# Fused combine and project stage: separate signals for queries and keys/values, and a shorter pipeline (11 tiles instead of 17)

### Which function is being tuned?

```python
# end of _L0_gnn_ref
y3 = jax.nn.relu(jnp.concatenate([x, p3], axis=1) @ Wm3.T + bm3)
x = _layernorm(y3 + x, ln3_g, ln3_b)
...
# reference: residual, norm and relu between the layers
x = x + _L0_gnn_ref(h, src, dst, ...)
h = jnp.maximum(_layernorm(x, axis=-1), 0.0)
# start of _L1_gnn_ref
q = (h @ Wq + bq).reshape(n, HD, HEADS) * scaling
k = (h @ Wk + bk).reshape(n, HD, HEADS)
v = (h @ Wv + bv).reshape(n, HD, HEADS)
```

### Which lines change?

The semaphores `c_both` and `c_sent` are split in two pairs, one for the queries and one for keys with values. `both` waits for and signals each half apart. VectorE's `emit` becomes `emit_kv`, which stands first in a turn, one tile later than `emit_q`, which stands last. The delays of the stages are cut on every engine: `both` from 17 to 11, the emission of keys and values from 18 to 12, the scatter of the queries from 19 to 13. No operation on data is added or dropped.

```diff
@@ -1636,8 +1636,8 @@
             y, cur, qo = (G[b][:, 0:UN, :] for b in (2, 1, 0))
             h, xT = (x[:, :].rearrange("p (n f) -> p n f", f=D) for x in sort.full)
             AT = W // D
-            c_stat2, c_sd2, c_norm2, c_h2, c_turned, c_xT, c_both, c_sent = (
-                sem("fused_" + n) for n in ("stat", "sd", "norm", "h", "turned", "xT", "both", "sent"))
+            c_stat2, c_sd2, c_norm2, c_h2, c_turned, c_xT, c_q, c_kv, c_q_sent, c_kv_sent = (
+                sem("fused_" + n) for n in ("stat", "sd", "norm", "h", "turned", "xT", "q", "kv", "q_sent", "kv_sent"))
             with scope() as st, block() as blk:
                 hT, o, pool = (ring(st, n) for n in ("hT", "o", "pool"))
                 okv = U[:, 0:2 * UN, :].rearrange("p (u k) f -> p u (k f)", k=2)
@@ -1664,9 +1664,9 @@
 
                     def by_rank(i, u):
                         t = i * UN + u
-                        g.wait_ge(c_sent, t + 1)
+                        g.wait_ge(c_q_sent, t + 1)
                         g.indirect_dma_start(qtab, bass.IndirectOffsetOnAxis(rank_ix[:, t:t + 1], 0), qo[:, u, :], None).then_inc(s_put[u], 16)
-                    staged(g, NT, UN, [(0, gather), (19, by_rank)])
+                    staged(g, NT, UN, [(0, gather), (13, by_rank)])
                     for u in range(UN):
                         g.wait_ge(s_put[u], (NT // UN) * 16)
 
@@ -1712,17 +1712,19 @@
                         v.scalar_tensor_tensor(out=nmr[:, t:t + 1], in0=mv2[:, u, 0:1], scalar=-1.0, in1=rstd[:, t:t + 1],
                                                op0=ALU.mult, op1=ALU.mult).then_inc(c_norm2, 1)
 
-                    def emit(i, u):
-                        t = i * UN + u
-                        v.wait_ge(c_both, t + 1)
+                    def emit_kv(i, u):
+                        v.wait_ge(c_kv, i * UN + u + 1)
                         v.wait_ge(s_st[u].sem, s_st[u].base + i * 16)
+                        v.tensor_tensor(okv[:, u, 0:2 * D], to_kv, v_kv[:, :], ALU.add).then_inc(c_kv_sent, 1)
+
+                    def emit_q(i, u):
+                        v.wait_ge(c_q, i * UN + u + 1)
                         if i:
                             v.wait_ge(s_put[u], i * 16)
-                        v.tensor_tensor(okv[:, u, 0:2 * D], to_kv, v_kv[:, :], ALU.add)
                         v.scalar_tensor_tensor(out=qo[:, u, :], in0=to_q, scalar=float(HD) ** -0.5, in1=v_q[:, :], op0=ALU.mult,
-                                               op1=ALU.add).then_inc(c_sent, 1)
-                    staged(v, NT, UN, [(18, emit), (5, join), (6, stats_y), (8, recip), (10, scale), (11, stats_x), (13, recip_x),
-                                       (NT + 12, lambda i, u: beside(v), 1)])
+                                               op1=ALU.add).then_inc(c_q_sent, 1)
+                    staged(v, NT, UN, [(12, emit_kv), (4, join), (5, stats_y), (6, recip), (7, scale), (8, stats_x), (9, recip_x),
+                                       (NT + 8, lambda i, u: beside(v), 1), (11, emit_q)])
 
                 @blk.scalar
                 def _(a):
@@ -1754,9 +1756,9 @@
                         t = i * UN + u
                         a.wait_ge(c_turned, t + 1)
                         if t >= AT:
-                            a.wait_ge(c_both, t - AT + 1)
+                            a.wait_ge(c_kv, t - AT + 1)
                         a.activation(xT[:, t % AT, :], turned_x(t), ACT.Copy).then_inc(c_xT, 1)
-                    staged(a, NT, UN, [(3, evac), (7, sqrt), (9, normal), (12, sqrt_x), (14, relu), (16, evac_x)])
+                    staged(a, NT, UN, [(2, evac), (5, sqrt), (6, normal), (8, sqrt_x), (9, relu), (10, evac_x)])
 
                 @blk.tensor
                 def _(pe):
@@ -1790,13 +1792,13 @@
                     def both(i, u):
                         t = i * UN + u
                         pe.wait_ge(c_xT, t + 1)
-                        if t:
-                            pe.wait_ge(c_sent, t)
-                        for place, wide_w in ((to_q, w_q), (to_kv, w_kv)):
+                        for place, wide_w, sent, done in ((to_q, w_q, c_q_sent, c_q), (to_kv, w_kv, c_kv_sent, c_kv)):
+                            if t:
+                                pe.wait_ge(sent, t)
                             for k in range(KC):
                                 m = pe.matmul(place, xT[:, t % AT, k * P:(k + 1) * P], wide_w[:, k, :], start=(k == 0), stop=(k == KC - 1))
-                        m.then_inc(c_both, 1)
-                    staged(pe, NT, UN, [(2, turn), (4, multiply), (15, turn_x), (17, both)])
+                            m.then_inc(done, 1)
+                    staged(pe, NT, UN, [(2, turn), (3, multiply), (10, turn_x), (11, both)])
 
                 @blk.sync
                 def _(sp):
@@ -1805,9 +1807,9 @@
                         sp.dma_start(cur[:, u, :], tab_t[bass.ds(i * UN + u, 1), :, :].rearrange("a p f -> p (a f)")).then_inc(s_cur[u].sem, 16)
 
                     def store(i, u):
-                        sp.wait_ge(c_sent, i * UN + u + 1)
+                        sp.wait_ge(c_kv_sent, i * UN + u + 1)
                         sp.dma_start(kvtab_t[bass.ds(i * UN + u, 1), :, :].rearrange("a p f -> p (a f)"), okv[:, u, :]).then_inc(s_st[u].sem, 16)
-                    staged(sp, NT, UN, [(0, load), (18, store)])
+                    staged(sp, NT, UN, [(0, load), (12, store)])
                     for u in range(UN):
                         sp.wait_ge(s_st[u].sem, s_st[u].base + NT // UN * 16)
             for c in (c_T, c_hT, c_mm, c_y, c_z, c_stat, c_sd, c_norm, c_out):
```

### Where does the old version spend its time?

How to read it: one execution, slowest core, us unless ns; L and a number is a source line. 1 busy time by engine, 2 the same in 40 slices (tenths; PEclk the granted TensorE clock), 3 DMA queues, 4 the chain that set the end, 5 groups by cost and what they waited for, 6 DMA issues and landing times. The chain is left out here.

```text
span 4896.9 us, 25420 instructions
## 1 busy us (share of the span) xinstructions
PE 1113.0 (23%) x4017; PEld 724.4 (15%) x4017; DVE 3334.7 (68%) x6520; ACT 1159.5 (24%) x2663; POOL 3483.8 (71%) x3686
## 2 busy tenths in 40 slices
PE   5434421115323302043222200039300000000005
PEld 4222211014111100032111100026100000000004
DVE  7888877645444444446455433358499999999996
ACT  5333322223222222233222222234100000000001
POOL 4777777766777777766777777754477777777764
PEclk8555555557555555566555555569755555555557
DMA  6666666656666666666666766654477787777774
GB/s 199 215 210 209 211 210 210 211 180 200 220 223 223 220 211 210 209 197 206 221 217 223 231 209 211 209 164 152 148 244 242 244 243 244 243 243 244 244 220 124
DMA packets 400911, 1039.58 MB, mean 212 GB/s; under 512 B 79703, under 2 KB 133092, under 8 KB 400748
## 3 DMA queue, kind: packets, MB, share of 16 engines
q0 software_dynamic: 209408, 628.59, 44.4%
q1 hardware_dynamic: 191340, 409.38, 22.1%
HBM read 649.96 MB, written 388.11 MB: 212 GB/s over the span
## 5 line engine op out<-in xcount | busy, mean ns | idle before, releaser
L538 POOL DMA_INDIRECT G<-tab,pass_lists x2349 | 2226.6, 948 | 726.3 <-issue 714.9
L558 DVE SCALAR_TENSOR_TENSOR G<-tail,pass_lists,G 128x256 f32<-128x256 f32 x1566 | 699.4, 480 | 1303.1 <-DMA G<-tab,pass_lists 1297.4
L1870 POOL DMA_INDIRECT kv<-kvtab,dst_ix x936 | 886.0, 947 | 285.1 <-issue 271.4
L599 ACT ACTIVATE tail<-G 128x512 f32<-128x512 f32 x783 | 471.0, 602 | 1764.4 <-DVE G L558 1722.8
L675 PE MATMUL tail<-weights,hT 128*128 128x256 f32 x588 | 305.0, 675 | 556.1 <-ACT hT L652 556.1
L601 ACT ACTIVATE wide<-G 128x256 f32<-128x256 f32 x783 | 296.7, 379 | 382.4 <-DVE G L558 371.1
L558 DVE SCALAR_TENSOR_TENSOR G<-wide,pass_lists,G 128x256 f32<-128x256 f32 x783 | 373.4, 477 | 0.6
L2059 PE MATMUL trio<-ident,state 128*128 128x128 f32 x6 | 2.0, 431 | 1317.6 <-DVEq L2081 1317.6
L1919 DVE TENSOR_TENSOR kv<-kv,wide 128x3072 f32<-128x3072 f32 x78 | 261.3, 3349 | 35.5 <-DMA kv<-kvtab,dst_ix 34.5
L675 PEld LDWEIGHTS tail<-weights,hT 128*128 128x128 f32 x588 | 172.9, 324 | 639.0 <-ACT hT L652 612.7
L1935 DVE TENSOR_REDUCE s<-kv 128x96 f32<-128x3072 f32 x78 | 261.0, 3346 | 0.0
(11 more groups left out here) (360 smaller groups left out, 3479.4 us busy)
## 6 DMA issues: line engine op xcount, KB each, us to landing
hist<-G SPq DMA_DIRECT2D x783, 384.0 KB, 2.9
G<-tab,pass_lists POOLq DMA_INDIRECT x2349, 3.0
ahist<-state SPq DMA_DIRECT2D x78, 408.0 KB, 4.0
tab<-o SPq DMA_DIRECT2D x147, 128.0 KB, 2.9
kv<-kvtab,dst_ix POOLq DMA_INDIRECT x936, 3.8
h<-tab SPq DMA_DIRECT2D x98, 128.0 KB, 3.5
G<-tab SPq DMA_DIRECT2D x98, 128.0 KB
kvtab<-U SPq DMA_DIRECT2D x49, 256.0 KB, 2.0
```

What stands on the lines that cost most here:

```text
L538: g.indirect_dma_start(G[b][:, k, :], None, tab, bass.IndirectOffsetOnAxis(src_ix[:, at:at + 1], 0)).then_inc(s_in[r].sem, 16)
L558: ins = v.scalar_tensor_tensor(out=G[b][:, k, :], in0=state2 if c == 2 else state[:, c, :], scalar=reset[:, at:at + 1], in1=G[b][:, k, :], ...
L599: a.activation(state, of[:, 0:2, :], ACT.Copy).then_inc(c_state.sem, 1)
L1870: g.indirect_dma_start(kvs[n % KB][:, k, :], None, kvtab, bass.IndirectOffsetOnAxis(dst_ix[:, at:at + 1], 0)).then_inc(s_kv[n % KB], 16)
```

### How long did it take before?

| | before |
|---|---|
| time, median of 3 runs | 4900.12 us (4899.79 to 4901.23) |
| the profiled execution's own time | 4898.65 us |
| its span | 4896.9 us |
| TensorE matmul busy, whole span | 1113.0 us (23%) |
| VectorE busy, whole span | 3334.7 us (68%) |
| GpSimd busy, whole span | 3483.8 us (71%) |
| first gather of the fused stage | at 3250.67 us |
| first and last `okv` addition of the stage (L1721) | at 3284.3 and 3477.5 us |
| barrier behind the stage, seen as VectorE's idle time | 11.95 us, to 3490.48 us |

### What happened to the run time?

Run time went up by 0.78%.

| | before | after |
|---|---|---|
| time, median of 8 runs each | 4901.11 us (4899.79 to 4903.96) | 4939.36 us (4937.38 to 4941.82) |
| ratio, 95% interval | | 1.0078 (1.0067 to 1.0089) |
| the profiled execution's own time | 4898.65 us | 4942.52 us |
| its span | 4896.9 us | 4940.7 us |
| first queries' product of the fused stage starts | at 3281.52 us | at 3273.98 us |

What follows compares the result with a forecast made beforehand. TensorE's work was taken to bound the fused stage's middle. Start at 3272 us plus 150 us of full turns and 32 us of shorter ones ends at 3454 instead of 3478.7, 24 us less: 4876.5 us, range 4871 to 4885.

Steps and rivals of the forecast that it cites:

- The step that failed: Fused stage, full turns: VectorE needs 3.4 us of the 3.95, so the shorter distances between stages should be hidden.
- The rival that was named: Fused stage: VectorE, ScalarE and TensorE wait for each other, 1 us in each of 38 full turns, about 4914 us; slower 0.03.
- the sum of the stage: Fused stage: first product near 3272 us, 38 turns 150 us, 11 turns 32 us; end at 3454 instead of 3478.7.
- the bound in the middle: Fused stage with all stages running: TensorE's own work, busy 30.00 of 30.00 us, bounds the pace.
- not 17: End of the fused stage: last 17 turns without TensorE turn or multiply stay at 4.025 us, 1.21 us idle a tile.
- a few hundredths: Middle of the fused stage: splitting the semaphores can free only a few hundredths of a microsecond per tile.
- the slack of VectorE: Full turns of the fused stage: VectorE needs 3.4 us of the 3.95, so shorter distances should be hidden.

### Why was the prediction wrong?

The prediction was 4876.5 us and faster with a chance of 0.93; the kernel took 4939.36 us against 4901.11, 0.8% slower.

**The main cause: VectorE empties the queries at the top of its turn and waits there for a product that TensorE makes late in the same turn.** Moving that emission one turn later, with everything else of the change kept, gives 4876.41 us instead of 4939.36. Leaving it in its turn but putting it last there gives VectorE the same order of work, and 4875.12 us. In the changed kernel VectorE stood idle 1.87 us at each query emission, and everything it did afterwards, the norms above all, came late for TensorE's next turn. This closed a ring of 5.28 us per tile where the kernel before took 4.025; over 41 tiles that is 51.4 us. The short distances are no cause by themselves (with them alone the kernel takes 4891.49 us), but they make the early emission dearer: with the split and the early emission at the long distances of before, the ring is 4.57 us and the kernel takes 4904.47 us, within the spread of the kernel before (4901.99, 4900.0 to 4905.8).

**The step that failed: "the shorter distances between stages should be hidden, since each result is still made a turn ahead or earlier in the same turn".** For the query emission that was false. It rested on the order of the list, in which `emit_q` stands last. `staged` doesn't run a list in its order:

```python
# staged, one turn of an engine's list
for delay, stage, count in stages:
    ...
    parts = stage(i + d, uu)
    if parts is not None:
        started.append(parts)
while started:
    started = [parts for parts in started if next(parts, False) is not False]
```

Calling a stage that has a `yield` only makes a generator, which starts in the loop behind, while a stage without a `yield` issues its instructions at the call. `emit_q` has none, so it comes ahead of `join`, the norms and all others. With one `yield` put in front of it the kernel is what the prediction took it to be, and takes 4875.12 us. Against the forecast of 4876.5 us the kernel lost 62.9 us: 41 gaps between queries' products at 5.28 instead of the forecast 3.95 us are about 55, and the last seven, 28.2 us in all instead of the forecast 2.9 each, about 8.

**The rival that was named had the right kind, and the wrong size and half the cause.** It said that the stages stand so close that the engines wait for each other in every turn, and that a stall of 1 us in each of 38 full turns would give about 4914 us. They did wait for each other in every turn, but the loss was 1.25 us against the old pace and 1.4 us against the pace possible, over 41 gaps, and it needed the early wait of VectorE: with the short delays and the joint emission of before, the stages stand as close, keep 4.025 us per tile and gain 10 us. Closeness set only the difference between a ring of 4.57 us and one of 5.28.

**Near, but not for this kernel: the sum of the stage.** The prediction had the first queries' product move from 3281 to 3272 us; it moved from 3281.52 to 3273.98. It had 38 full turns at 3.95 us and 11 shorter ones at 2.9. In the changed kernel neither came: the gaps were 5.28 us, and the last seven 4.0 us each. With the emission a turn later, 39 gaps between queries' products take 3.89 us (3275.47 to 3427.08) and the last nine 3.2 us (to 3455.85); the last emission ends at 3459.5 us, where the forecast had 3454 and the kernel before 3478.5. So the stage ended 19 us earlier in that trace and not 24. That the whole kernel then took 4876.41 us, so close to the 4876.5 forecast, is in part luck: executions of the kernel before alone range from 4900.0 to 4905.8 us.

**Wrong, at little cost: the bound in the middle.** The prediction took TensorE's 30.00 of 30.00 us busy for the bound. But the kernel before was bound by a ring as well, made by its joint signal: TensorE began the next queries' product only when VectorE had emitted both halves, and VectorE began to emit only when both products were there. One turn in its middle (L1797 are the two products, L1721 and L1722 VectorE's emissions of keys with values and of queries):

```profile
3349.87 1.10 PE L1797 MATMUL wide<-weights,full 128*128 128x256 f32 x4
...
3350.81 1.88 PE L1797 MATMUL tail<-weights,full 128*128 128x512 f32 x4
...
3352.73 0.69 DVE L1721 TENSOR_TENSOR U<-tail,weights 128x512 f32<-128x512 f32 x1 [0.62 <-PE tail L1797]
...
3353.34 0.41 DVE L1722 SCALAR_TENSOR_TENSOR G<-wide,weights 128x256 f32<-128x256 f32 x1
...
3353.90 1.10 PE L1797 MATMUL wide<-weights,full 128*128 128x256 f32 x4
```

Queries' product to keys' and values' product 0.94 us, to their emission 1.92, to the query emission 0.61, to the next queries' product 0.56: together 4.03 us, the whole period. The same four steps take the same times at the stage's end (3470.62 to 3474.65 us), and that is why the pace stayed at 4.025 us there, in the last 13 turns (not 17), with TensorE idle for 0.99 us in eleven of them and 1.21 in two. Once the ring is open, the pace is 3.89 us: the split was worth 0.14 us per tile in the middle, not a few hundredths.

So a full busy share did not mean that nothing was left: TensorE reads 30.00 of 30.00 us at 4.025 us per tile and at 3.89. The Trainium skill, Perfetto Trace Analysis, section Identifying the Most-Contended Engine, says that matmul busy time is no good measure of how near TensorE is to its limit, because matmuls are pipelined. This trace agrees. The weight loads' busy time moves with the pace instead: from 3310 to 3400 us it is 59.3 us before and 60.9 with the emission a turn later, 2.7% more, where the pace rose by 3.5% (4.025 to 3.89).

**Misread: the slack of VectorE.** It was read as 25.02 us busy of 30, so 0.67 us free in a turn of 4.025. That much slack can't absorb an idle stretch of 1.87 us in the middle of its order, however early the rest of its work could be done. A share of busy time says nothing on when in a turn the free time lies.

### What carries over to other kernels?

Where engines run software-pipelined lists, read the real order of each engine's instructions before judging a delay, from the trace or from the issue order of the program, not from the order of the source list. Emit a result in the turn of its product only behind the engine's other work, or at the top of the turn after, which here was the same order: an engine that waits early delays all that its producer needs for the next turn. When two engines wait for each other in every turn, add up the steps from start to start around the ring. If the sum is the period, open the ring at one place; here that gave 3.89 us per tile, while the longer distances with the early emission kept left it at 4.57. Do the sum also where an engine reads as fully busy: the 4.025 us of the kernel before were a ring too.

The Trainium skill, Perfetto Trace Analysis, section Optimization Strategy, tells the reader to take the gaps of the engine that one optimizes and find which instruction will signal the semaphore it waits for. Done on one engine here, TensorE's gap of 0.40 us ahead of the transpose of the normalised tile (L1789) points to relu on ScalarE; only followed once round does it lead to the 1.87 us on VectorE.

### What did the runs show of the hardware that was not expected?

TensorE's granted clock fell once inside the stage after, at its end. Busy time by stretch (PEclk is the third number from the end):

```profile
3482.00:3488.00 6.00, 4.94 (x16) 2.32 (x14) 4.13 (x18) 1.73 (x5) 1.69 (x2) 1.00 0.17 66
3488.00:3494.00 6.00, 3.84 (x10) 2.45 (x10) 3.19 (x15) 1.73 (x5) 0.75 (x1) 0.72 0.17 67
3494.00:3500.00 6.00, 4.07 (x13) 1.77 (x11) 4.13 (x22) 2.24 (x7) 1.20 (x2) 1.00 0.17 66
```

The timeline of the turn it fell in (L1789 is the transpose of the normalised tile, L1799 the queries' product):

```profile
3490.17 0.47 PE L1789 MATMUL wide<-ident,full 128*128 128x128 f32 x2 [2.16 <-ACT full L1753]
...
3490.44 2.07 PE L1799 MATMUL wide<-weights,full 128*128 128x256 f32 x4
```

The mean of 0.72 over these 6 us is a mixture of the two levels, 1.2 and 2.4 GHz: the queries' product took 2.07 us there instead of 1.12. Ahead of it TensorE had stood idle for 2.16 us, as the turns no longer had a `turn` or a `multiply`. That one turn took 6.22 us (3490.44 to 3496.66) instead of 5.28, so the clock cost about 1 us of the 38 and is not the cause. The Trainium skill, TensorE: Matmul & The Clock Gate, section What's actually happening, describes two states of the clock, with activity releasing the throttle; the rows agree with it in that the clock was back at 1.00 in the next stretch.
